# The second product from a centred copy: GpSimd writes x1 minus its mean into the space of x, and from tile 6 on the matmuls are 512 columns wide

**Trace summary.** How to read it: one execution, slowest core, us unless ns; L and a number is a source line. 1 busy time by engine, 2 the same in 40 slices (tenths; PEclk the granted TensorE clock), 3 DMA queues, 4 the chain that set the end, 5 groups by cost and what they waited for, 6 DMA issues and landing times.

```text
span 1023.1 us, 15368 instructions; the slowest of 8 cores (1020.1 to 1023.1 us)
## 1 busy us (share of the span) xinstructions
PE 970.1 (95%) x6684; PEld 628.2 (61%) x6684; DVE 430.7 (42%) x488; ACT 74.7 (7%) x79; POOL 84.6 (8%) x124
## 2 busy tenths in 40 slices
PE   0658999999999999999999999999999999999998
PEld 0225666666666666666666666666666666666665
DVE  3014766667556765576524322222122212221223
ACT  0642100000000000000002000000000000000000
POOL 7000111100110011010000000000000000000000
PEclk9979999999999999999999999999999999999999
DMA  9999999999999999999548366655665566556611
GB/s 139 168 163 171 168 170 169 171 168 152 145 147 146 149 142 148 145 145 147 85 70 125 54 133 124 104 103 105 123 113 98 103 120 115 98 105 117 123 43 42
DMA packets 36723, 129.22 MB, mean 126 GB/s; under 512 B 2480, under 2 KB 2864, under 8 KB 36656
## 3 DMA queue, kind: packets, MB, share of 16 engines
q0 software_dynamic: 31616, 111.16, 71.8%
q1 hardware_dynamic: 5040, 17.08, 4.3%
HBM read 222.60 MB, written 16.78 MB: 234 GB/s over the span
## 4 chain that ended last, share of the span: by engine, by line
PE 90%; DMA 5%; DVE 1%; another core or an unknown queue 1%; POOL 1%; issue 1%; ACT 1%; DVEq 0%; ACTq 0%; POOLq 0%
PE pslot L454 86%; DMA X<-xt_in 5%; PE pslot L582 1%; PE pslot L607 1%; PE pstat L472 1%; POOL X L175 1%; ACT sq L216 1%; DVE uu__52 L331 0%; DVE W L279 0%; PE pmisc L466 0%; PE pmisc L480 0%; PE pstat L498 0%; DVE tt__51 L326 0%; DVE X L332 0%
## 5 line engine op out<-in xcount | busy, mean ns | idle before, releaser
L454 PE MATMUL pslot<-X,W 128*128 128x342 bf16 x6144 | 921.7, 309 | 21.6 <-DMA X<-xt_in 21.0
L454 PEld LDWEIGHTS pslot<-X,W 128*128 128x128 bf16 x6144 | 596.2, 98 | 334.9 <-issue 34.2
L425 DVE SCALAR_TENSOR_TENSOR tt__51<-nbc,pslot 128x1026 f32<-128x1026 f32 x31 | 39.9, 1288 | 312.8 <-PE pslot L582 312.8
L326 DVE SCALAR_TENSOR_TENSOR tt__51<-nbc,pslot 128x1026 f32<-128x1026 f32 x32 | 41.2, 1288 | 117.4 <-PE pslot L454 117.3
L291 DVE TENSOR_TENSOR W<-W,mb 128x4096 bf16<-128x4096 bf16 x30 | 68.8, 2292 | 7.4 <-DVE mb L288 5.0
L240 ACT ACTIVATE sq<-X 128x1024 bf16<-128x1024 bf16 x32 | 33.8, 1057 | 410.6 <-DVE X L332 410.6
L260 DVE TENSOR_TENSOR MK<-MK 128x2048 bf16<-128x2048 bf16 x32 | 39.0, 1218 | 51.9 <-DMA MK<-mk_in 51.9
L206 POOL DMA_DIRECT2D W<-w_in x32 | 22.8, 714 | 444.2 <-PE pslot L582 389.2
L167 POOL DMA_DIRECT2D MK<-mk_in x32 | 23.0, 720 | 346.1 <-DVE ms L266 345.2
L431 DVE SCALAR_TENSOR_TENSOR X<-uu__52,cst,X 128x1024 f32<-128x1024 f32 x31 | 39.8, 1284 | 5.1 <-DVE uu__52 L428 4.7
L332 DVE TENSOR_TENSOR X<-uu__52,X 128x1024 bf16<-128x1024 f32 x32 | 39.2, 1225 | 3.7 <-DVE uu__52 L331 0.5
(11 more groups left out here) (94 smaller groups left out, 150.1 us busy)
## 6 DMA issues: line engine op xcount, KB each, us to landing
W<-w_in POOLq DMA_DIRECT2D x62, 1024.0 KB, 12.8
MK<-mk_in POOLq DMA_DIRECT2D x32, 1024.0 KB, 12.0
yt_out<-X SPq DMA_DIRECT2D x31, 512.0 KB, 8.3
X<-xt_in POOLq DMA_DIRECT2D x16, 512.0 KB, 39.6
W<-w_in POOLq DMA_DIRECT2D x8, 256.0 KB, 71.3
W<-a_in POOLq DMA_DIRECT2D x1, 1024.0 KB, 10.4
X<-b_in POOLq DMA_DIRECT2D x1, 1024.0 KB, 16.7
yt_out<-X SPq DMA_DIRECT2D x2, 171.0 KB, 2.7
```

The source lines that it names most:

```text
L326: v.scalar_tensor_tensor(as3(tt_[:]), as3(nbc[:]), colsum(slot), pieces3(slot), op0=ALU.mult, op1=ALU.add).then_inc(sEv, 1)
L425: v.scalar_tensor_tensor(as3(tt_[:]), as3(nbc[:]), colsum(slot), pieces3(slot), op0=ALU.mult, op1=ALU.add).then_inc(sFe, 1)
L454: ins = t.matmul(piece(slot, c), lhs(i, kt), src[:, kt, PC * c:PC * (c + 1)], start=start, stop=stop, skip_group_check=True)
```

**Starting point.**

| what | value |
|---|---|
| time, median of 3 runs | 1024.52 us |
| profiled execution: its own time | 1024.61 us |
| profiled execution: span of its slowest core | 1023.1 us |
| TensorE (PE) busy | 970.1 us, 95% |
| VectorE (DVE) busy | 430.7 us, 42% |
| GpSimd (POOL) busy | 84.6 us, 8% |
| matmul line of both products (L454) on the chain that ended last | 86% |

**Reference program.**

```python
def _layernorm(x, axis=-1, eps=1e-5):
    m = jnp.mean(x, axis=axis, keepdims=True)
    v = jnp.var(x, axis=axis, keepdims=True)
    return (x - m) / jnp.sqrt(v + eps)

# x: (8192, 4096) after flattening; weight, W_base: (4096, 4096); mask: blocks of 32 x 32
w_masked = weight * (block_sum(mask) > 0)
x = x + _layernorm(x) @ w_masked.T                     # x1
x_flat = _layernorm(x)
probs = softmax(x_flat @ W_router.T)                   # 8 experts, the 2 best, renormalised: combine
h = einsum('nd,erd->ner', x_flat, A)                   # rank 16
expert_out = einsum('ner,eor->no', h * combine[:, :, None], B) * 2.0
x = x + x_flat @ W_base.T + b_base + expert_out
```

**Modification.** GpSimd writes `X1 + nbc` (x1 minus its mean) into the 32 tiles of X during the second product, in lots of 4 to 6 behind the weight loads of tiles 3 to 8. From tile 6 (`NR`) on, TensorE reads X instead of X1, in two matmuls of 512 columns for each step instead of three of 342, and the eviction leaves out the mean and the column sum. The last tile is done in pieces of 512, 256 and 256 columns. What lay in X moves: the output tiles (2 instead of 4), the LoRA matrix B and the statistics go to the space of the mask, the LoRA rows to that of the squares.

```diff
-NST = 4
+NST = 2
+NR = 6
...
-        ssb = [ln1f[:, 0:512], ln2f[:, 0:512]]
+        ssb = [ln1f[:, 0:512], mkflat[:, 0:1024].bitcast(F32)]
...
+        bp = mkflat[:, D:2 * D]
+        yst = [mkflat[:, 2048 * i:2048 * (i + 1)].bitcast(F32) for i in range(NST)]
+        cexp = sqflat[:, 0:T]
+        hw = sqflat[:, 2 * T - TC:2 * T]
...
+        def halves2(slot):
+            return psl[slot][:, 0:T]
+
+        def centred(n):
+            return n >= NR
...
+        LAST = ((0, 512), (512, 768), (768, 1024))
+
+        LOTS = (0, 6, 10, 16, 22, 28, 32)
...
+                if 3 <= n < 9:
+                    g.wait_ge(sCa, 8)
+                    for kt in range(LOTS[n - 3], LOTS[n - 2]):
+                        g.tensor_tensor(X[:, kt, 0:T], X1[:, kt, 0:T], nbc[:, 0:T], op=ALU.add).then_inc(sXg, 1)
...
-            v.memset(hw[:, T:TC], 0.0)
             v.wait_ge(sCm, 1)
+            v.memset(hw[:, T:TC], 0.0)
...
-                v.scalar_tensor_tensor(as3(tt_[:]), as3(nbc[:]), colsum(slot), pieces3(slot),
-                                       op0=ALU.mult, op1=ALU.add).then_inc(sFe, 1)
-                v.wait_ge(sFe, n + 1)
-                own(v.tensor_tensor(uu_[:, 0:T], tt_[:, 0:T], rbc[:, 0:T], op=ALU.mult))
+                if not centred(n):
+                    v.scalar_tensor_tensor(as3(tt_[:]), as3(nbc[:]), colsum(slot), pieces3(slot),
+                                           op0=ALU.mult, op1=ALU.add).then_inc(sFe, 1)
+                    v.wait_ge(sFe, n + 1)
+                    own(v.tensor_tensor(uu_[:, 0:T], tt_[:, 0:T], rbc[:, 0:T], op=ALU.mult))
+                else:
+                    v.tensor_tensor(uu_[:, 0:T], halves2(slot), rbc[:, 0:T], op=ALU.mult).then_inc(sFe, 1)
+                    v.wait_ge(sFe, n + 1)
...
-            for i, (c, lo, hi) in enumerate(((2, 684, 1024), (0, 0, 342), (1, 342, 684))):
+            for i, (lo, hi) in enumerate(LAST):
                 v.wait_ge(sF, NT + i)
-                if i == 0:
-                    own(v.tensor_copy(qr[:, 0:1], colsum(slot)))
-                own(v.scalar_tensor_tensor(tt_[:, lo:hi], nbc[:, lo:hi], qr[:, 0:1], piece(slot, c)[:, 0:hi - lo],
-                                           op0=ALU.mult, op1=ALU.add))
-                own(v.tensor_tensor(uu_[:, lo:hi], tt_[:, lo:hi], rbc[:, lo:hi], op=ALU.mult))
+                own(v.tensor_tensor(uu_[:, lo:hi], psl[slot][:, 512 * i:512 * i + hi - lo], rbc[:, lo:hi], op=ALU.mult))
...
+            def mm2(slot, i, kt, start):
+                for h in range(2):
+                    t.matmul(halves2(slot)[:, 512 * h:512 * (h + 1)], lhs(i, kt), X[:, kt, 512 * h:512 * (h + 1)],
+                             start=start, stop=False, skip_group_check=True)
...
-                        mm3(slot, i, kt, X1, kt == 0, False)
+                        if not centred(n):
+                            mm3(slot, i, kt, X1, kt == 0, False)
+                        else:
+                            if n == NR:
+                                t.wait_ge(sXg, kt + 1)
+                            mm2(slot, i, kt, kt == 0)
...
+                    elif centred(n):
+                        for h in range(2):
+                            ins = lora_b_at(n, 512 * h, 512 * h, 512 * (h + 1))
+                        ins.then_inc(sF, 1)
...
-                    for c in (2, 0, 1):
+                    for p, (lo, hi) in enumerate(LAST):
                         for kt in range(NT):
-                            t.matmul(piece(slot, c), lhs(i, kt), X1[:, kt, PC * c:PC * (c + 1)],
+                            t.matmul(psl[slot][:, 512 * p:512 * p + hi - lo], lhs(i, kt), X[:, kt, lo:hi],
                                      start=(kt == 0), stop=False, skip_group_check=True)
-                        lora_b(n, c).then_inc(sF, 1)
+                        lora_b_at(n, 512 * p, lo, hi).then_inc(sF, 1)
```

More of the change, by code:

```diff
@@ L73, in build_core_program @@
         x1flat = X1[:].rearrange("p a c -> p (a c)")
-        xflat = X[:].rearrange("p a c -> p (a c)")
-        ln2f = xflat[:, 0:8192].bitcast(F32)
+        mkflat = MK[:].rearrange("p a c -> p (a c)")
+        sqflat = sq[:].rearrange("p a c -> p (a c)")
         ln1f = x1flat[:, 16 * TC:16 * TC + 1024].bitcast(F32)
-        ssb = [ln1f[:, 0:512], ln2f[:, 0:512]]
+        ssb = [ln1f[:, 0:512], mkflat[:, 0:1024].bitcast(F32)]
         bdf, idf = cst[:, 0:128], cst[:, 128:256]
@@ L129, in build_core_program @@
         sHw = e(nc.semaphore("lora_hw_ready"))
+        sXg = e(nc.semaphore("x1_tile_centred"))
         sF = e(nc.semaphore("second_product_tile_done"))
@@ L156, in prog_sync @@
             last = NT - 1
-            for i, (lo, hi) in enumerate(((684, 1024), (0, 342), (342, 684))):
+            for i, (lo, hi) in enumerate(LAST):
                 y.wait_ge(sY, last + 1 + i)
@@ L412, in prog_vector @@
             own(v.tensor_tensor(uu_[:, 0:T], tt_[:, 0:T], rbc[:, 0:T], op=ALU.mult))
+            v.wait_ge(sCm, 1)
             v.memset(hw[:, T:TC], 0.0)
-            v.wait_ge(sCm, 1)
             v.tensor_tensor(hw[:, 0:512], uu_[:, 0:512], pS[:], op=ALU.mult)
@@ L583, in lora_b, with lora_b_at @@
                                     hw[:, PC * c:PC * (c + 1)], start=False, stop=True, skip_group_check=True)
+                def lora_b_at(m, at, lo, hi):
+                    return t.matmul(psl[(m + 1) % 2][:, at:at + hi - lo], bp[:, 128 * m:128 * (m + 1)], hw[:, lo:hi],
+                                    start=False, stop=True, skip_group_check=True)
                 if n < NT - 1:
                     for kt in range(NT):
-                        mm3(slot, i, kt, X1, kt == 0, False)
+                        if not centred(n):
[4 more added lines that the diff above has]
+                            mm2(slot, i, kt, kt == 0)
                         if n == 0 and kt == 3:
@@ L599, in prog_tensor @@
                             ins.then_inc(sF, 1)
-                    if n >= 1:
+                    if n >= 1 and not centred(n):
                         for c in range(3):
```

**Outcome.** Run time went up by 1.5%.

The changed kernel took 1041.23 us (median of 5 runs), the kernel before 1024.7 us beside it: a ratio of 1.0154, 95% interval 1.0139 to 1.0169, so 1.5% slower. The profiled execution took 1042.36 us, its span 1040.8 us on core 4. A few runs in which one die ran at a lower clock are left out of every ratio.

What follows compares the result with a forecast made beforehand. TensorE was taken to bound the second product; about 4 us saved by wide tiles and 1 us at the end, with the additions costing nothing, gave 1019.6 us, range 1014.5 to 1026.

Steps and rivals of the forecast that it cites:

- GpSimd's additions, said to be off the path: Second product: 32 GpSimd additions cost nothing if in time for tile 6; 91 us remain, 2.85 us an addition.
- VectorE's operations may hold it up: Second product: VectorE's operations might delay GpSimd's additions, whose price no row gave; no size was put on it.
- VectorE's lighter evictions save nothing; it has waited: Wide tiles of the second product: less eviction work on VectorE gains 0 us, because VectorE already waited.
- The strongest way to the other side: Tile 6, second product: at 3.2 us per GpSimd addition, TensorE waits about 11 us; time about 1031 us.
- The wide matmuls: Second product: two 512-column matmuls replace three of 342, saving 0.17 to 0.28 us a tile, 4.2 to 7.0 over 25.
- the surplus: Second product: 2.7 to 4.4 ns per matmul beyond its columns' time; if it grows with columns, under 1 us saved.
- The end: Behind the last matmul: VectorE's 1.86 us becomes about 1.0 and the last store shrinks by a quarter, saving 1 us.

**Why the prediction was wrong.**

The main cause: while GpSimd runs its additions back to back, a VectorE operation with two inputs in SBUF can be kept from running over many of them. One multiplication of the eviction, 1.23 us long by itself, took 32.74 us behind 15 additions; the next tile's PSUM slot stayed full, and TensorE waited 19.0 us for it. With the evictions rewritten so that each operation has at most one input in SBUF, and the additions left as they were, the kernel took 1019.23 us instead of 1041.23 (0.6% faster than the kernel before instead of 1.5% slower).

- **GpSimd's additions, said to be off the path while each took under 2.85 us: the bound held, and the conclusion failed.** This is the step that went wrong. The additions' cost was put at nothing because only their being late for tile 6 was weighed. They came 12.17 / 6 = 2.03 us apart, and TensorE waited for none of them; it waited 19.0 us for an eviction that they kept from running. The Trainium skill's GPSIMD Engine Reference (section 3.1) gives 4497 ns for an fp32 addition of 2048 elements, and the estimate of 2.25 us worked out from it was near the 2.03 us measured.
- **"VectorE's operations may hold it up": the conflict was seen, but its direction was wrong.** Only GpSimd was thought to suffer. Where VectorE came in between two additions, GpSimd lost about 1 us (a lot of six took 13.14 us instead of 12.17); where it did not come in, VectorE lost 31.5 us (32.74 - 1.23).
- **"VectorE's lighter evictions save nothing; it has waited": true, and it hid the risk.** VectorE sat idle over 10 us of each tile of 14.5 us, but its evictions free the PSUM slots, and there are two. A delay of one tile is absorbed: a multiplication of 13.01 us in tile 3 cost TensorE nothing. One of 32.74 us is not.
- **The strongest way to the other side was the wrong one.** It had TensorE wait in tile 6 for late additions; it waited in front of tile 3 for a slot.
- **The wide matmuls: right.** A tile took 14.35 us instead of 14.53, so 0.18 of the forecast 0.17 to 0.28, and 25 tiles saved 25 x 0.18 = 4.5 us. A tile has 64 of the 512-column matmuls (63 are in the trace), with a pitch of (14.07 - 0.38) / 63 = 217.3 ns, 4.0 over its 213.3, where 342 columns had 4.4 over: so the surplus goes with the matmul and not with the columns.
- **The end: right in direction, somewhat small.** From the end of the last matmul to the end of the span it was 1040.8 - 1037.45 = 3.35 us instead of 1023.1 - 1018.17 = 4.93, so 1.6 us saved where 1 was forecast.

The sum with what was measured, on the slowest core of the profiled execution: the span before of 1023.1 us + 3.2 for a later start + 19.0 for the wait + 1.8 for the tile behind it (16.09 instead of 14.26, at a granted clock of 0.88) - 4.5 - 1.6 = 1041.0 us, against a span of 1040.8. The 3.2 us are not the additions': VectorE's operation just before the first of them already began at 562.95 us instead of 559.75. In this execution the cores reached tile 0's eviction between 574.2 and 580.2 us, before between 574.7 and 577.0; why this one was late stays open.

The wait is not the same on every core: it was 13.0 to 19.0 us in this execution, and 11.0 on two cores of the kernel with the additions and narrow matmuls. It may change from one execution to the next too. In the profiled one all eight cores took 1034.0 us or more. In the three other runs between 1038 and 1042 us, 16 of the 24 cores took 1027.6 to 1031.0 us, and eight took 1033.2 to 1039.7. The time of a run is that of its slowest core. No trace of those runs is kept, so that VectorE was kept out for less time on the quicker cores is likely but not shown.

Without the additions, and with everything else of the change, the kernel was 0.53% faster than before (profiled execution 1018.96 us); with the additions and narrow matmuls it took 1046.55; with the additions moved to the pauses between the evictions, 1021.32. All but the wait and the tile behind it behaves as forecast: 1019.6 us had been predicted.

The Trainium skill's SBUF — State Buffer (section "SBUF: two separate sides") has VectorE and GpSimd share a pair of ports under an exclusive lock, which an instruction of GpSimd that reads SBUF, or one of VectorE with two inputs in SBUF, holds to its end against the other. The runs agree with that division: an eviction's first operation, with one input in PSUM, kept its 1.29 us also in the midst of a lot (at 651.51 us, 0.29 us after the lot began), while the multiplications, with two inputs in SBUF, were kept out. A lock that went to the waiting engine after each instruction would have cost VectorE one addition, 2.03 us; here it waited for 15.

**What to carry to other kernels.**

Before giving idle GpSimd a run of elementwise work, list the VectorE operations of that stretch that have two inputs in SBUF, and ask what waits behind them: an engine that is 42% busy can still be the one that frees the bottleneck's buffers. Look also at which signal starts each of the two: here one report of TensorE released both a lot and an eviction. Either leave one of their inputs in PSUM, which cost nothing here, or make GpSimd's lots start at the end of an eviction and end before the next. Both brought out the 0.4 to 0.6% that the wide matmuls were worth.

**What the runs showed of the hardware that was not expected.**

- The lock-out outlasts many instructions and even GpSimd's pauses for issuing a transfer: VectorE's multiplication waited through lots of four, six and five additions with two issues of 0.74 us between them. On six of eight cores it was 32.7 us, on the others 30.8 and 24.7; the multiplication for LoRA's first matrix, in the first lot, waited only for the addition under way (1.86 us in all). On every core the two long waits, of tiles 0 and 3, began 0.26 to 0.28 us after the first addition of a lot, and the short ones, of LoRA's first matrix and of tile 4, 1.35 and 1.7 us after it. Whether that moment decides when VectorE gets in was not tried and stays open.
- A wait of 19 us cost TensorE 1.8 us more than itself on the slowest core, and 1.5 to 2.6 on the other five with a wait of 19.0: the granted clock was 0.56 over the wait and 0.88 over the tile behind it, and 1.00 before it and in the wide tiles.
